# Attentions that project a pair of samples in one product, two pairs ahead, with routing in groups and another order in the gated fusion

## The diff under test

In the four attentions, the turned rows, queries and keys of two samples lie side by side, so that one product makes 204 columns. Queries of a pair are made in the first step of a loop turn and keys in the second, for the pair two later (before, the next pair); `qT`, `kT`, `v` and `z` have two buffers by pair, and the norms run three pairs ahead. The loop turns four times over two pairs each. In `l1a` the mix of queries and of keys is for a pair each, and the six filling products ahead of the scores are gone. The gated fusion makes its fused transposes and output products one group later. Routing normalises, makes logits and takes the two best in groups of four samples, and finds the owner of each tile after the rows' places. Six filling products end each half of the sub-space experts' TensorE program, and eight begin their output part.

```diff
-    ahead = 2
+    ahead = 3
...
-            def queries_and_keys(n, j):
-
-                pe.wait_ge(xT_ready, 2 * n + j + 1)
-                for bank, wt in ((0, wq), (1, wk)):
-                    for t in range(HT):
-                        for c in range(C):
-                            pe.matmul(ps[:, j, bank, t * L:(t + 1) * L], wt[:, c, t * 128:(t + 1) * 128],
-                                      xT[:, j, c, :], start=(c == 0), stop=(c == C - 1))
...
+            def projected(wt, side):
+                for t in range(HT):
+                    for c in range(C):
+                        last = pe.matmul(block_at(side, t), wt[:, c, t * 128:(t + 1) * 128],
+                                         xT[:, c, :, :].rearrange("p j n -> p (j n)"), start=(c == 0), stop=(c == C - 1))
+                return last
+
+            def queries(n, side):
+                pe.wait_ge(xT_ready, n + 1)
+                projected(wq, side).then_inc(q_ps, 1)
+
+            def keys(side):
+                projected(wk, side).then_inc(k_ps, 1)
...
-            with pe.Fori(0, B // 2) as i:
-                for j in range(2):
-                    scores(i + j, 1 - j)
-                    outputs(i, j)
-                    transposes(i + 1, j)
-                    fill(pe, g, ps[:, j, 0, :], 2)
-                    outputs_back(i, j)
-                    queries_and_keys(i + 1, j)
-                    if project:
-                        out_transposes(i, j)
-                    values(i + 1, j)
-                    if project:
-                        out_products(i, j)
-                    turn(i + j, 1 - j)
+            with pe.Fori(0, B // 4) as two:
+                for u in range(2):
+                    i = 2 * two + u
+                    for j in range(2):
+                        scores(i + j, (u + j) % 2, 1 - j)
+                        outputs(i, u, j)
+                        if not j:
+                            transposes(i + 2, u, 0)
+                        fill(pe, g, ps[:, j, 0, :], 2)
+                        outputs_back(i, j)
+                        if j:
+                            keys(1)
+                        else:
+                            queries(i + 2, 0)
+                        if project:
+                            out_transposes(i, j)
+                        values(j, j)
+                        if project:
+                            out_products(i, j)
+                        turn(i + j, 1 - j)
...
+                    for j in range(2):
+                        below_maximum(i + j, 1 - j)
+                        divide(i, j, steps)
+                        if j:
+                            begin_last(i + 3, entering)
+                            if not conv:
+                                kept_keys(i + 2, u)
+                        else:
+                            if experts:
+                                add_rows_back(i + 3, entering)
+                            if two_norms:
+                                begin_first(i + 3, entering)
+                        kept_values(i + 2, u, j, j)
+                        if conv:
+                            mix(i + 2, u, j, entering)
+                        if j:
+                            end_last(i + 3, (u + 1) % 2)
+                        elif two_norms:
+                            end_first(i + 3, entering)
+                        if not keep:
+                            add_up(i, j, steps)
...
-            for q in range(G + 1):
+            for q in range(G + 2):
                 if q < G:
                     lin_products(q)
-                if q:
-                    mix_transposes(q - 1)
+                if q >= 2:
+                    fused_transposes(q - 2)
+                    out_products(q - 2)
                 if q < G:
                     lin_values(q)
-                if q:
+                if 1 <= q <= G:
+                    mix_transposes(q - 1)
                     gate_hidden(q - 1)
...
-            normalise_all(int(two_norms), residual, z, lambda ins: ins.then_inc(z_ready, 1))
...
+                spread_of(0, 0)
+                spread_of(0, 1)
+                scaled(0, 0)
+                spread_of(1, 0)
+                for q in range(1, G):
+                    if q + 1 < G:
+                        spread_of(0, q + 1)
+                    scaled(0, q)
+                    spread_of(1, q)
+                    scaled(1, q - 1)
+                    if q >= 2:
+                        kept(q - 2)
+                scaled(1, G - 1)
+                kept(G - 2)
...
+            two_best(0)
+            two_best(1)
+            two_best(2)
+            kept(G - 1)
+            two_best(3)
```

More of the change, by code:

```diff
@@ L513, in groups, with zT_at, block_at, two_blocks @@
             return slice(2 * a, 2 * a + 2)
-        def zT_at(j):
-            return ps[0:K, j, 2, D:D + C * L]
+        def zT_at(side):
+            return ps[0:K, side, 2, 0:C * 2 * L]
+        def block_at(side, t):
+            return ps[:, side, t // 2, (t % 2) * 2 * L:(t % 2 + 1) * 2 * L]
+        def two_blocks(side):
+            return ps[:, side, 0, 0:4 * L]
+        def v_at(side, bank):
+            return ps[0:L, side, bank, 0:D]
         def head_oT_at(j):
@@ L589, in scores @@
                         rows = slice(HP * r, HP * (r + 1))
[L590 removed]
+                        last = pe.matmul(ps[0:L, j, r, t * L:(t + 1) * L], qT[rows, par, t, j, :], kT[rows, par, t, j, :],
                                          start=not mask, stop=True, skip_group_check=bool(mask))
@@ L601, in turn, with outputs @@
                     last.then_inc(pT_ps, 1)
-            def outputs(i, j):
+            def outputs(i, par, j):
                 pe.wait_ge(pT_ready, 4 * i + 2 * j + 2)
@@ new lines, in _ @@
+            queries(0, 0)
+            values(0, 0)
+            keys(1)
+            values(1, 1)
+            pe.wait_ge(const_ready, 3 if mask else 1)
+            scores(0, 0, 0, later=0)
+            pe.wait_ge(v_ready, 2)
+            transposes(1, 1, 1)
+            queries(1, 1)
+            values(0, 1)
+            values(1, 1, bank=3)
+            pe.wait_ge(q_ready, 2)
+            keys(1)
+            turn(0, 0)
+            with pe.Fori(0, B // 4) as two:
[9 more added lines that the diff above has]
+                        if j:
+                            keys(1)
+                        else:
[6 more added lines that the diff above has]
+                        turn(i + j, 1 - j)
@@ L645, in _, with xT_copies @@
         @block.scalar
         def _(act):
-            def xT_copies(n, j):
-                act.wait_ge(xT_ps, 2 * n + j + 1)
+            def xT_copies(n, side):
+                act.wait_ge(xT_ps, n + 1)
                 if two_norms:
                     for c in range(C):
-                        last = act.activation(xT[:, j, c, :], zT_at(j)[:, c * L:(c + 1) * L], ACT.Identity,
+                        both = zT_at(side)[:, 2 * c * L:2 * (c + 1) * L].rearrange("p (j n) -> p j n", j=2)
+                        last = act.activation(xT[:, c, :, :], both, ACT.Identity,
@@ L657, in xT_copies, with copies @@
                 else:
-                    last = act.activation(xT[:, j, :, :].rearrange("p c n -> p (c n)"), zT_at(j), ACT.Copy)
+                    last = act.activation(xT[:, :, :, :].rearrange("p c j n -> p (c j n)"), zT_at(side), ACT.Copy)
                 last.then_inc(xT_ready, 1)
-            def qk_copies(n, j):
-                act.wait_ge(qkv_ps, 2 * n + j + 1)
-                for bank, dst, bias in ((0, qT, "bq"), (1, kT, "bk")) if conv else ((0, qT, "bq"),):
+            def copies(dst, bias, side):
+                for t in range(HT):
@@ L664, in qk_copies @@
                     if bias in w.where:
[L665 to L671, removed]
+                        last = act.activation(dst[:, t, :, :].rearrange("p j n -> p (j n)"), block_at(side, t),
+                                              ACT.Identity, bias=w.at(bias)[:, t:t + 1])
+                    elif t == 0:
+                        act.activation(dst[:, 0:2, :, :].rearrange("p t j n -> p (t j n)"), two_blocks(side), ACT.Copy)
+                    elif t == 2:
+                        last = act.activation(dst[:, 2, :, :].rearrange("p j n -> p (j n)"), block_at(side, 2), ACT.Copy)
@@ new lines, in copies, with q_copies, k_copies @@
+                return last
+            def q_copies(n, par, side, mixed=True):
+                act.wait_ge(q_ps, n + 1)
+                if conv and mixed:
+                    act.wait_ge(q_mixed, n)
+                copies(raw_q if conv else qT[:, par], "bq", side).then_inc(q_ready, 1)
+            def k_copies(n, mixed=True):
+                act.wait_ge(k_ps, n + 1)
+                if mixed:
+                    act.wait_ge(k_mixed, n)
+                copies(raw_k, "bk", 1).then_inc(k_ready, 1)
@@ L693, in head_oT_copies @@
```

(173 more changed lines are left out.)

249 lines of the change are left out of this document (91 added, 158 removed).

## The computation

```python
h = h + _L0_attn_ref(...)   # retention, not touched
h = h + _L0_ffn_ref(...)    # softmax attention "l0f", then 8 experts, 2 per token
h = h + _L1_attn_ref(...)   # softmax attention "l1a", scores and neighbours mixed along the tokens
h = h + _L1_ffn_ref(...)    # norm, router, 8 experts, 2 per token
h = h + _L2_attn_ref(...)   # local softmax attention "l2a", linear attention, gate over both ("l2b")
h = h + _L2_ffn_ref(...)    # sub-space experts
h = h + _L3_attn_ref(...)   # causal softmax attention "l3a"
h = h + _L3_ffn_ref(...)    # 16 experts that choose tokens

# what a softmax attention computes for a sample, 12 heads of 16 features
q, k, v = x @ Wq + bq, x @ Wk + bk, x @ Wv + bv
attn = softmax(q @ k.T / sqrt(16) + mask)
out = (attn @ v) @ Wo + bo
```

## Baseline

| What | us |
|---|---|
| median of 3 runs (2264.69 to 2273.41) | 2270.46 |
| the profiled execution, its own time | 2271.28 |
| its span | 2269.6 |
| 89.5 to 247.5, attention l0f: PE busy 149.10, DVE busy 115.03 | 158.0 |
| 247.5 to 300.8, its routing: PE busy 31.62, DVE busy 30.69 | 53.3 |
| 458 to 686, attention l1a: PE busy 172.83, DVE busy 165.54 | 228.0 |
| 686 to 760, its routing: PE busy 36.85, DVE busy 47.81 | 74.0 |
| 920 to 1115, attention l2a: PE busy 159.29, DVE busy 129.94 | 195.0 |
| 1115 to 1275, gated fusion: PE busy 129.60, DVE busy 50.16 | 160.0 |
| 1790 to 1940, attention l3a: PE busy 145.02, DVE busy 94.81 | 150.0 |

### One profiled run, no edit

One profiled execution on the slowest core, in us unless ns is written; L12 is line 12 of the kernel. 1 busy time (PEld: TensorE's weight loads), 2 busy tenths in 40 slices (PEclk: granted clock), 3 DMA queues, 4 the chain that ended last, 5 costly groups with the idle time before them and its releaser, 6 DMA issues. The chain is left out here.

```text
span 2269.6 us, 42119 instructions
## 1 busy us (share of the span) xinstructions
PE 1888.7 (83%) x14574; PEld 1434.2 (63%) x14574; DVE 1243.9 (55%) x3587; ACT 920.8 (41%) x2104; POOL 335.8 (15%) x312
## 2 busy tenths in 40 slices
PE   5899789967785799789898559985899899758997
PEld 3688579956664799567665323332233688548997
DVE  1477632248876322377533558777788466792221
ACT  1255233324441121245432458766788244311121
POOL 1000021132201211442000000000000000123443
PEclk8999789979995899689997759996899699888999
DMA  5000356510002565110000670003100000404663
GB/s 188 1 0 0 121 148 168 140 28 11 11 0 106 137 165 154 50 36 11 0 1 0 75 152 2 1 1 65 22 1 0 21 0 0 116 23 106 168 165 59
DMA packets 68839, 139.29 MB, mean 61 GB/s; under 512 B 16803, under 2 KB 49635, under 8 KB 67683
## 3 DMA queue, kind: packets, MB, share of 16 engines
q1 hardware_dynamic: 50179, 121.03, 20.5%
q0 software_dynamic: 18528, 16.64, 3.5%
HBM read 115.37 MB, written 16.83 MB: 58 GB/s over the span
## 5 line engine op out<-in xcount | busy, mean ns | idle before, releaser
L2160 DVE TENSOR_TENSOR l2s_gated<-l2s_hidden,ps 128x408 f32<-128x408 f32 x512 | 263.0, 574 | 75.2 <-PE ps L2107 41.2
L2139 ACT ACTIVATE l2s_hidden<-ps,pack_l2f 128x408 f32<-128x408 f32 x512 | 266.3, 602 | 46.8 <-PE ps L2100 46.2
L2100 PE MATMUL ps<-sub_zs,sub_up 128*128 x512 | 177.2, 348 | 21.5 <-ACTq L2134 19.5
L1431 PE MATMUL ps<-l_xtT,l_up 96*128 96x128 f32 x1584 | 188.0, 275 | 3.4 <-DVE l_xtT L1651 3.4
L1431 PEld LDWEIGHTS ps<-l_xtT,l_up 96*128 96x128 f32 x1584 | 185.3, 192 | 4.4 <-DVE l_xtT L1651 4.4
L2107 PE MATMUL ps<-sub_gs,sub_spread 96*128 x512 | 177.8, 347 | 7.5 <-DVE l2s_gated L2160 7.3
L125 PE MATMUL ps<-pack_const 128*128 128x512 bf16 x394 | 118.5, 435 | 40.7 <-PEq L159 15.8
L1442 PE MATMUL ps<-l_down,l_hidden 128*128 x792 | 139.4, 326 | 0.0
L2100 PEld LDWEIGHTS ps<-sub_zs,sub_up 128*128 128x128 bf16 x512 | 50.6, 99 | 136.4 <-ACT l2s_hidden L2139 78.4
L1442 PEld LDWEIGHTS ps<-l_down,l_hidden 128*128 128x128 f32 x792 | 127.2, 190 | 0.0
L2117 PE MATMUL ps<-l2s_gated,sub_down 128*32 128x408 f32 x1024 | 114.9, 521 | 1.2 <-DVE l2s_gated L2160 1.2
(11 more groups left out here) (447 smaller groups left out, 3914.4 us busy)
## 6 DMA issues: line engine op xcount, KB each, us to landing
l_up<-in_l_up SPq DMA_DIRECT2D x66, 576.0 KB, 4.6
l3c_wg<-in_l_gate SPq DMA_DIRECT2D x16, 576.0 KB, 6.1
l3c_wu<-in_l_up SPq DMA_DIRECT2D x16, 576.0 KB, 8.0
l3c_wd<-in_l_down SPq DMA_DIRECT2D x16, 576.0 KB, 4.2
slots_out<-l_y SPq DMA_DIRECT2D x66, 96.0 KB
l_down<-in_l_down SPq DMA_DIRECT2D x8, 675.0 KB, 9.1
sub_gs<-l2g_g_parts SPq DMA_DIRECT2D x48, 102.0 KB, 3.6
l_down<-in_l_down SPq DMA_DIRECT2D x8, 576.0 KB, 7.8
```

What stands on the lines that cost most here:

```text
L1431: last = pe.matmul(hid_bank(i, half)[:, t * 128:(t + 1) * 128], up[:, i % 3, c, n * 128:(n + 1) * 128], xtT[:, i % 2, c, :], start=(c == 0 ...
L2100: pe.matmul(up_bank(n), up_parts[:, s, t * 128:(t + 1) * 128], zs[:, s, ds(q * GB, GB), :], start=True, stop=True).then_inc(up_ps, 1)
L2139: act.activation(hidden[:, n % kept, :], up_bank(n), ACT.Gelu_apprx_tanh, bias=w.at("b1")[:, s * MT + t:s * MT + t + 1]).then_inc(hid_read ...
L2160: dve.tensor_tensor(gated[:, n % (2 * RG), :], hidden[:, n % kept, :], gate_bank(n), ALU.mult)\
```

## Forecast, written ahead of the run

TensorE was taken to bind the first attention, VectorE close behind, and a chain through copies and mix the second. Loops 53 us, openings -16, fusion 13, routing 18: 68 us less, to about 2202 us, range 2165 to 2238.

## Timing with the edit

Change in run time: -2.5%.

The changed kernel took 2212.32 us (median of 10 runs, 2207.18 to 2223.14) against 2270.75 us of the kernel before (10 runs, 2263.57 to 2274.02): a ratio of 0.9754 [0.9733, 0.9774], 58 us less. The profiled execution took 2223.0 us, as long as the longest of these ten (the profiled one before took 2271.3 us), with a span of 2221.3 us and a mean granted clock of 0.883, so its stages sum to 48 us of gain and not 58.

What follows compares the result with a forecast made beforehand.

Steps and rivals of the forecast that it cites:

- The sum of 68 us: Whole kernel: 53 us from attention loops, less 16 for openings, plus 13 for gated fusion and 18 for routing.
- 18 were forecast: Second attention: 11.2 us a sample falls to some 9.8 with VectorE binding, 22 us, less about 4 for its opening.
- The mechanism was the forecast one: Second attention: made two pairs ahead, ScalarE's copies (1.21 us wait) and VectorE's mix (1.52 us wait) leave the path.
- First, third and last attentions: Their loops: 9 us gained in each of first and last, about 13 in the third, before longer openings.
- an opening costs 4 us: Ahead of each attention loop: one more pair of norms and projections, about 4 us each, 16 in all.
- Products of 204 columns: Attention projections: 24 products for two samples should take 4.14 us in place of 5.84, from 48 in 8.28 us.
- Gated fusion: 13 us forecast: Gated fusion: moving fused rows a group later saves about 3.3 of 3.45 us waited per group, in four groups.
- Routing: 18 us forecast: Routing: groups of four samples overlap waits for GpSimd and logits, 12 us in the two-norm case, 6 in the other.
- The rival: Attentions: old periods stay, openings cost 6 us each, clock about a tenth less; about 2300 us; slower given 0.03.

## Review

### Why the prediction was right in its total and wrong in most of its terms

The forecast was 2202 us (2165 to 2238) and faster by over 0.5%; the kernel took 2212.3 us against 2270.8, so the direction and the range hold. The sum of 68 us was close to the 58 measured because errors cancelled, and that is luck: `l1a` gave 13 us more than forecast and filling products that had no price gave 8.6, while the fusion and the routing, forecast at 31 us, gave about nothing in the profiled run.

**The main cause: the second attention, `l1a`, is 31 us shorter (211.3 to 180.2 us); 18 were forecast** (22 for the loop less 4 for its opening). The kernel before with only this attention made new took 2229.3 us, 41 us less, and the stage took 180.8 us in it. The mechanism was the forecast one: queries and keys are made two pairs ahead, so the product, ScalarE's copies, VectorE's mix and the scores no longer follow each other within a step. With the scores made to wait for the running mix again, and all else new, the stage took 199.0 us and the kernel 2236.5 (the granted clock of the stage fell with it, from 0.88 to 0.81). The size was off, in the new period: I took the step from 11.2 to 9.8 us a sample, and the loop went from 11.25 to 9.03, so 35.5 us in 16 samples and not 22; the 4 us for opening and ends were about right. The forecast had VectorE bind with its work as it stood, 9.3 to 9.9 us a sample in the old loop. It does bind (96 to 97% busy), but its work is 8.6 us now. One part of that is the mix: eight operations over a pair hold VectorE for 5.1 us (queries from 576.96 to 579.50, where the next operation starts, keys from 567.18 to 569.73), where eight for each sample held it for 2.95 (535.78 to 538.73), 5.9 for two. The rest of the difference was not separated.

**First, third and last attentions: 31 us less three openings of 4 were forecast, 19 in all; in the profiled run their three stages are 13 us shorter, and putting the old code back in all three cost 4 to 8 us (2216.3 us: 4 above the changed kernel's median, with overlapping intervals, and 8 when each is held against the kernel before as measured beside it).** The shorter loops came: once settled, row maxima are 7.60 us apart in `l0f` (8.22 before), 7.80 in `l2a` (8.58) and 7.91 in `l3a` (8.32), which would be 29 us if all 16 samples ran at that pace. The step that failed is that an opening costs 4 us. In `l0f` the first head outputs were turned at 120.9 us instead of 114.0, behind a 3.47 us wait for the third pair's normalised rows: an opening of 7 us, and the stage as a whole stayed at 244.7 us (244.8 before). In `l3a` it was the loop that gave less, 0.4 us a sample and not 0.5 to 0.6; the stage kept 2.9 us. Products of 204 columns were dearer than the forecast had them: 187 ns each in the loop (12 in 2.24 us), not the 172 of its source (48 in 8.28 us). `l2a` is 9.9 us shorter in the profiled run, but some 5 of them came with the old code as well: it took 175.4 and 175.3 us in two runs, the new code 170.2 to 176.3 in five. Why is open, and so is why the sub-space experts took 5 us less with the old code in those two runs.

**Gated fusion: 13 us forecast, none in the profiled run (145.8 to 146.7 us) and about 2 in others (142.4 to 143.3 us with the new order, 145.0 with the old).** I took one wait of 3.45 us times four groups. The last two groups have no later group of work to hide behind and still wait 3.44 and 3.98 us; and the products ahead of the two groups that no longer wait do so themselves, 1.59 us, and take 7.42 us instead of 5.64, at a granted clock of 0.77 in place of 1.00.

**Routing: 18 us forecast, 13.5 measured (5.8 and 7.7), and given back.** The waits that I named (3.01 us for GpSimd, 9.23 us for logits) went as forecast, but for 2.28 and 0.64 us of the second. What I passed over in the diff is that the owners of the tiles are found later. The first weights then leave at the same time as the gather of the rows (284.75 and 284.98 us; ten us apart before, 282.67 and 292.84); the rows land late, TensorE idles 1.64 us, the granted clock falls from 1.00 to about 0.5, the lower of its two levels (1.2 and 2.4 GHz), and the first tiles take 5.49 us each instead of 2.94. In the profiled run the two expert stages lost 7.5 and 7.3 us. With the owners found early again the kernel took 2204.5 us, 8 less. With 20 filling products in place of 12 ahead of it the first tile of l0 kept its clock and took 2.94 us, yet the kernel stayed at 2212.1 us: the fill starts the tile 1.3 us later, in l1 it left 1.88 us of idle time and a first tile of 4.57 us, and the dip is not the same in every run (in the one whose scores wait for the mix again, one tile of 5.24 us behind 2.58 us of idle time).

The Trainium skill's page "TensorE: Matmul & The Clock Gate", section "Part 1: The HAM clock gate", says that the throttled clock is the default, that activity releases it, and that the number of slow products varies between runs of one kernel. The traces agree in the last point as far as kernels with the same code in this place can show it: two slow tiles of l0 in the changed kernel, one in the kernel whose scores wait for the mix again.

**Not counted at all: the filling products around the sub-space output, 8.6 us.** The stage went from 35.8 us at a granted clock of 0.57 to 27.2 at 1.00; without these fills the kernel took 2222.9 us, 10.6 more, and the stage was at 35.8 again. The prediction does not name them, though the profile before shows the low clock there.

The rival, that VectorE would hold all four loops at their old period and the clock would fall in the attentions, to 2300 us, did not come: the periods fell in all four, as said above, and the granted clock was 0.88 in `l1a` (0.89 before) and 0.90 in `l2a` (0.87 before).

### What to carry to other kernels

Where every engine of a loop waits for the next within one step, look for the link that can be made a whole step earlier: in `l1a` one such link was worth 19 of 31 us, while saving TensorE's time in loops that were nearly balanced was worth 4 to 8 us in three: ask also what the longer opening costs (7 us in `l0f`, where 4 were counted). When a change moves a small step to a later place, ask what else that step starts: here a load of weights that then met a gather, at 8 us. And read the granted clock of short stages between long ones; fourteen filling products bought 8.6 us in one.

### What the runs showed of the hardware that was not expected

- An fp32 product of 204 columns took 187 ns (12 in 2.24 us), one of 102 columns 122 ns (24 in 2.92 us), both over 96 rows and 128 output partitions in the loop of `l0f`, after and before: doubling the columns saved 23% of the time.
- 1.64 us of idle time, and 0.82 more behind 0.40 us of work, were followed in one run by 15 us at a granted clock of 0.55 under a dense stream of products. In another, 2.58 us of idle time were followed by a single slow tile. The same holds over all runs whose owners are found late: behind 2.58, 2.89 and 3.05 us of idle time the first two products were already slow (0.63 to 0.64 us) and one tile was; behind 1.33 to 2.31 us, six times, they were not yet (0.39 to 0.40 us), and two tiles were slow in five of the six, one (4.57 us) in the sixth. What decides between them was not found.
- A gather whose rows were awaited was used 5.7 us after its issue (284.98 to 290.66) when the weights left with it; with the weights ten us ahead, its rows were there 3.35 us after the issue at the latest (283.22 to 286.57).
- The untouched sub-space experts took 488.4 and 489.1 us in the two runs with the old `l2a` and the new `l1a`, 493.3 to 494.0 in the runs with the new `l2a`, and 492.7 in the kernel before, which has the old one too. From 80 to 120 us into their loop the granted clock was 1.00 in the first two, 0.91 in the changed kernel and in the kernel before. No run tells why.
